# Generating a state-space kernel: whole products copied out and diagonal blocks picked by the stores; GpSimd's wave tables and first weights in a later place

**Trace summary.** The page is one execution under the profiler, slowest core; times in us unless marked ns, Lnnn a source line. Parts: engine busy times, 40 slices in busy tenths (PEclk is TensorE's granted clock), DMA queues, the critical chain, the costliest instruction groups (busy, mean ns, idle before and its releaser), DMA issues.

```text
span 2582.2 us, 45622 instructions
## 1 busy us (share of the span) xinstructions
PE 1903.1 (74%) x15954; PEld 1437.9 (56%) x15954; DVE 1671.6 (65%) x3999; ACT 1211.0 (47%) x2875; POOL 1125.1 (44%) x991
## 2 busy tenths in 40 slices
PE   0246766932999777873999978989849999497577
PEld 0223332622877656652877746777638788365364
DVE  7888867387433478876433368888855455677645
ACT  5323212412665565552655556676624344454252
POOL 8720001992465255550466314546403653242334
PEclk9868887965999988886999989999969999777799
DMA  2300000664888757764788729999947787455383
GB/s 83 83 33 0 0 1 2 234 220 180 268 253 239 218 150 195 195 180 166 244 238 248 196 78 232 235 224 225 224 157 233 228 254 211 101 155 141 105 283 102
DMA packets 390167, 439.93 MB, mean 170 GB/s; under 512 B 287920, under 2 KB 339306, under 8 KB 365452
## 3 DMA queue, kind: packets, MB, share of 16 engines
q1 hardware_dynamic: 359324, 394.98, 50.9%
q0 software_dynamic: 26304, 41.18, 8.2%
q10 hardware_dynamic: 4368, 1.57, 0.3%
HBM read 272.81 MB, written 97.73 MB: 143 GB/s over the span
## 4 chain that ended last, share of the span: by engine, by line
PE 39%; DVE 21%; DMA 10%; issue 10%; ACT 6%; POOL 5%; DVEq 4%; POOLq 2%; ACTq 2%; SPq 1%; PEld 0%; PEldq 0%
PE ps L195 8%; PE ps L1105 7%; PE ps L197 7%; PE ps L196 7%; PE ps L1122 5%; DMA residual_rows<-arena 4%; DMA arena<-arena 3%; POOL residual_rows L1230 2%; DMA arena<-normed_rows,arena 2%; DVE arena L1820 2%; ACT arena L1788 2%; PE ps L313 1%; DVE arena L1830 1%; ACTq L1792 1%; PE ps L2302 1%
## 5 line engine op out<-in xcount | busy, mean ns | idle before, releaser
L2826 POOL TENSOR_SCALAR w_raw<-w_raw 128x1024 f32<-128x1024 f32 (+5 forms) x168 | 175.8, 1102 | 669.3 <-DVEq L186 360.0
L1105 PE MATMUL ps<-arena 128*128 128x256 f16 (+3 forms) x3864 | 452.9, 261 | 4.5 <-issue 2.9
L1173 DVE TENSOR_TENSOR arena<-ps,arena 128x256 f16<-128x256 f32 (+1 forms) x506 | 193.7, 383 | 305.3 <-ACT arena L1151 303.3
L1122 PE MATMUL ps<-arena 128*128 128x256 f16 (+1 forms) x2574 | 372.9, 275 | 0.6 <-DVE arena L1173 0.2
L1105 PEld LDWEIGHTS ps<-arena 128*128 128x128 f16 (+1 forms) x3864 | 341.7, 100 | 55.7 <-issue 16.7
L195 PE MATMUL ps<-arena 77*64 77x256 f16 (+5 forms) x992 | 251.8, 286 | 125.0 <-DMA arena<-arena 32.7
L1122 PEld LDWEIGHTS ps<-arena 128*128 128x128 f16 (+1 forms) x2574 | 241.5, 98 | 40.2 <-DVE arena L1173 6.3
L2832 POOL TENSOR_TENSOR w_staged<-w_raw,w_staged 128x1024 f16<-128x1024 f32 (+3 forms) x136 | 255.7, 1896 | 12.0 <-issue 1.1
L197 PE MATMUL ps<-arena 77*64 77x256 f16 (+5 forms) x992 | 250.0, 283 | 0.0
L196 PE MATMUL ps<-arena 77*64 77x256 f16 (+5 forms) x992 | 249.6, 283 | 0.0
L1208 POOL DMA_INDIRECT arena<-normed_rows,arena x117 | 119.9, 1024 | 239.1 <-DVEq L560 108.8
(11 more groups left out here) (381 smaller groups left out, 4442.8 us busy)
## 6 DMA issues: line engine op xcount, KB each, us to landing
arena<-split_experts SPq DMA_DIRECT2D x46, 1088.0 KB, 6.7
arena<-split_experts SPq DMA_DIRECT2D x46, 1028.0 KB, 5.8
w_raw<-in_we SPq DMA_DIRECT2D x32, 1024.0 KB, 6.4
split_experts<-w_staged SPq DMA_DIRECT2D x32, 1024.0 KB, 4.7
arena<-split_experts SPq DMA_DIRECT2D x23, 1408.0 KB, 7.6
arena<-split_experts SPq DMA_DIRECT2D x23, 768.0 KB, 5.4
w_raw<-in_we SPq DMA_DIRECT2D x16, 704.0 KB, 5.1
split_experts<-w_staged SPq DMA_DIRECT2D x16, 704.0 KB, 3.8
```

What stands on the lines that cost most here:

```text
L1105: last = pe.matmul(F.up_out(t, j, g), F.wu(k, a_, g, d, j), F.xe[:, k, b_, d * w:(d + 1) * w], start=g == 0 and d == 0 and n == 0, stop=d ...
L1122: last = pe.matmul(o, F.hh[0:m, F.part(t, j), a_, q * P:(q + 1) * P], F.wd(k, b_, m, j), start=j == 0 and n == 0 and q == 0, stop=j == F.N ...
L1173: dve.tensor_tensor(F.hh[0:m, r, 1, 0:w], hf, F.hh[0:m, r, 0, 0:w], ALU.subtract).then_inc(F.s_h, 1)
L2826: pool.tensor_scalar(v, v, WSCALE, 1.0, ALU.mult, ALU.mult)
```

**Old kernel.**

| | us |
|---|---|
| median of 3 runs (lowest, highest) | 2592.95 (2584.06, 2596.91) |
| profiled execution, its own time | 2583.98 |
| its span, first to last instruction | 2582.2 |
| PE, DVE, ACT, POOL busy | 1903.1, 1671.6, 1211.0, 1125.1 |
| mean granted clock of TensorE, as a share of 2.4 GHz | 0.878 |

**Reference program.**

```
dt = exp(log_dt);  A = A_re + 1j*A_im;  C = C_re + 1j*C_im
dC = C * (exp(dt*A) - 1) / A
K[d,l] = 2 * Re( sum_n dC[d,n] * exp(dt[d]*A[d,n]*l) )
y = causal convolution of x[:,:,d] with K[d,:],  + x * D_skip[d]
```

**Modification.** The products leave PSUM as they are: ACT copies each of the eight banks whole into `sums` (128x4096, in the place of table `w`), as soon as it is full. DVE adds the skip to the first column of every 16-wide block, in one instruction over 256 columns, and the stores read the diagonal blocks out of `sums`: store e reads partitions 16e to 16e+15, and from each of the 32 groups the e-th run of 16. The block mask, the sums over blocks and the copy in `kk` are gone; `s_st` now passes from ACT to DVE and back.

POOL no longer starts with the angles. It splits context, router and biases as soon as they have landed, then waits until DVE's tables are ready (`kg.s_t`), splits pieces 0 to 2, makes the FiLM rows without their wait, then the angles, then pieces 3 and 4. ACT's four sines with their wait for the angles move from the generation into `Attn0.act_kernel`. `turns` moves from the place of `kd` to that of `kt`.

```diff
--- before.py
+++ after.py
@@ -1971,7 +1971,7 @@
                 self.e2 = ar.f32(D, 16)
                 self.v = ar.f32(D, 16)
                 self.w = ar.f32(D, 16)
-                self.kk = self.w[:, 0:32, :]
+                self.sums = self.w.rearrange("p a b -> p (a b)")
                 self.s_d = sem("kgen_dve")
                 self.s_a = sem("kgen_act")
                 self.s_t = sem("kgen_tables_ready")
@@ -2013,11 +2013,6 @@
                 step(self.y, self.y, ACT.Sin, scale=SIN_SCALE, bias=cst[:, C_PHR + 2:C_PHR + 3])
                 act.wait_ge(self.s_d, 8)
                 times(self.w, RE, ACT.Exp, 16)
-                act.wait_ge(s_ang, 1)
-                for table in (base, base0):
-                    act.activation(table[:, :, 0, :], table[:, :, 0, :], ACT.Sin, scale=SIN_SCALE, bias=quarter)
-                    act.activation(table[:, :, 1, :], table[:, :, 1, :], ACT.Sin, scale=SIN_SCALE)
-                act.drain().then_inc(s_dft, 1)
                 self.store()
 
             def dve_part(self):
@@ -2123,16 +2118,9 @@
                 for t in range(NT):
                     dve.bn_stats(st6[:, t, :], x[:, t, :])
 
-                for bk in range(8):
-                    dve.wait_ge(self.s_k, bk + 1)
-                    m = self.e2.rearrange("p a b -> p (a b)")[:, 512 * (bk % 4):512 * (bk % 4 + 1)]
-                    m4 = shaped(m, (4, 8, 16))
-                    mask = cst[:, C_MASK:C_MASK + 8].unsqueeze(1).unsqueeze(3).to_broadcast([P, 4, 8, 16])
-                    dve.tensor_tensor(m4, shaped(ps[:, bk, :], (4, 8, 16)), mask, ALU.mult)
-                    dve.drain()
-                    dve.tensor_reduce(self.kk[:, 4 * bk:4 * bk + 4, :], m4.rearrange("p g d b -> p g b d"), X, ALU.add)
-                dve.drain()
-                dve.tensor_tensor(self.kk[:, :, 0], self.kk[:, :, 0], dsk[:], ALU.add)
+                dve.wait_ge(self.s_st, 1)
+                first = self.sums.rearrange("p (g e b) -> p g e b", e=8, b=16)[:, :, :, 0]
+                dve.tensor_tensor(first, first, dsk[:].unsqueeze(2).to_broadcast([P, D // 8, 8]), ALU.add)
                 dve.drain().then_inc(self.s_st, 1)
 
             def pe_part(self):
@@ -2145,10 +2133,15 @@
                         m.then_inc(self.s_k, 1)
 
             def store(self):
-                act.wait_ge(self.s_st, 1)
+                for bk in range(8):
+                    act.wait_ge(self.s_k, bk + 1)
+                    act.activation(self.sums[:, 512 * bk:512 * (bk + 1)], ps[:, bk, :], ACT.Copy)
+                act.drain().then_inc(self.s_st, 1)
+                act.wait_ge(self.s_st, 2)
+                blocks = self.sums.rearrange("p (g e b) -> p g e b", e=8, b=16)
                 for e in range(8):
                     act.dma_start(kdram.rearrange("(g e) (a b) -> e a g b", e=8, b=16)[e],
-                                  self.kk[16 * e:16 * e + 16]).then_inc(self.s_kd, 16)
+                                  blocks[16 * e:16 * e + 16, :, e, :]).then_inc(self.s_kd, 16)
 
 
 
@@ -2165,7 +2158,7 @@
         base0 = f0w[:, 1536:2560].rearrange("p (t c f) -> p t c f", t=2, c=2)
         kd = f0w[:, 2560:3072].rearrange("p (t l) -> p t l", t=2)
         kt = f0w[:, 3072:3584].rearrange("p (t d) -> p t d", t=2)
-        turns = f0w[:, 2560:3072].rearrange("p (t f) -> p t f", t=2)
+        turns = f0w[:, 3072:3584].rearrange("p (t f) -> p t f", t=2)
         odd = f0w[:, 3584:3840]
         times_ = f0w[:, 3840:3844]
         quarter = f0w[:, 3844:3845]
@@ -2314,6 +2307,11 @@
 
             def act_kernel(self):
 
+                act.wait_ge(s_ang, 1)
+                for table in (base, base0):
+                    act.activation(table[:, :, 0, :], table[:, :, 0, :], ACT.Sin, scale=SIN_SCALE, bias=quarter)
+                    act.activation(table[:, :, 1, :], table[:, :, 1, :], ACT.Sin, scale=SIN_SCALE)
+                act.drain().then_inc(s_dft, 1)
                 act.wait_ge(self.s_kp, 1)
                 act.activation(kt.rearrange("p t d -> p (t d)"), ps[:, 7, :], ACT.Copy).then_inc(self.s_ka, 1)
                 act.wait_ge(s_wdb, 128)
@@ -2954,7 +2952,6 @@
                     pool.drain()
                 pool.drain().then_inc(s_ang, 1)
 
-            angles()
             pool.wait_ge(s_tmp, N_TMP)
 
             n_step = [0]
@@ -2989,12 +2986,13 @@
                 film_steps.append(n_step[0])
 
             split = pool_piece(pool)
+            pool.wait_ge(kg.s_t, 1)
             for step_ in STREAM:
                 if step_ is e3:
                     e3.pool_part(pool)
                 elif step_ == "film rows":
-                    pool.wait_ge(s_end[2], 1)
                     film_rows()
+                    angles()
                 elif isinstance(step_, Attn):
                     for n in BESIDE[step_]:
                         split(n)
```

**Outcome.** Run time went down by 0.76%.

The changed kernel takes 2569.44 us (median of 16 runs, 2555.71 to 2583.60), the kernel before 2588.47 (16 runs, 2581.66 to 2597.45). The ratio is 0.9924, with a 95% interval of 0.9906 to 0.9943: by that ratio 19.7 us less (14.7 to 24.3). The profiled execution took 2560.86 us, its span is 2559.1 instead of 2582.2.

The account below looks back on a forecast made before the run. DVE, slowed by POOL beside it, was taken to bound the stretch before the head loop. Terms 9.0 + 6.9 - 1.5 - 2.8 + 3.9 - 1.5 gave 14.0 us, subtracted from the median 2592.95: 2579 us, range 2566 to 2590.

Parts of the forecast that it names:

- rival (d): POOL's interference with DVE all but vanishes, tables 11 us earlier: gain 20 to 21 us, 2572; chance 0.10.
- copies instead of masks, up to the first store: Behind the tables, ACT's copies and DVE's skip replace masks and sums: first store issued 6.9 us sooner.
- first round: First head round: MLP pieces now beside it hold a few scalar and two-operand DVE instructions, loss 1.5 us (0 to 10).
- 12.0 excess, 3 stays: DVE's table arithmetic: POOL costs it 12.0 us, of which 3 remain from early splits; tables 9 us earlier.
- unchanged and twice 7.04 us: ACT's eight store issues, now picking 64-byte runs: length bounded between these two, taken as unchanged.
- rival (a): Stores issue at half the speed because reads are cut finer: +7.0 us, gain 7, 2586; chance 0.12.
- 8.9, gain 3.9: Inner norm's end, beside angles instead of MLP pieces: 8.9 us instead of 12.7, gain 3.9 (0 to 7).
- 512-wide at 0.55: POOL's angles: each 512-wide instruction priced at 0.55 us, angles ready at 134.5, or 138 with DVE's interference.
- no wait: ACT's sines in the head stage: reached at 146.6, after the angles at 138, so POOL does not delay them.
- Rival (c): POOL's angles come too late, at 175.1, and delay the loop: 12.8 us slower, 2606; chance 0.05.
- Rival (b): POOL also holds the first head round's maximum and replace instructions: up to 10 us more lost, gain 4, 2589; chance 0.11.
- 1.28 once, or in each pass ... cost nothing: Exponentials' table returning in the head loop: 1.28 us per load, covered by slack; up to 2 us if not.

Follow-up runs that it names:

- e6: Changed kernel with the angles put back at the head of POOL's list; one execution, 2574.14 us.
- e7: Changed kernel with POOL's first weights split early, while DVE builds the tables, angles still late; one execution, 2575.93 us.
- e8: Changed kernel with masks, sums and contiguous stores put back, and POOL's first weights held until the end of the generation; one execution, 2584.94 us.
- e1: Kernel before with only ACT's whole copies and the picking stores, POOL's order and sines as before; ratio 0.9971.
- e4: Kernel before with the MLP's two weight pieces split inside the loop of head steps, not beside the inner norm; one execution, 2571.98 us.
- e9: Changed kernel with a tiny exponential behind the sines, MLP pieces split in the loop, and multiplications in six of the angles' scalar instructions; ratio 0.9922.
- e10: Changed kernel with the tiny exponential and the angles' multiplications, MLP pieces left behind the angles; ratio 0.9923.
- e2: Changed kernel with masks, sums and contiguous stores put back, keeping only the new POOL order and moved sines; ratio 0.9955.
- e3: Changed kernel with one tiny exponential on ACT behind its four sines; one execution, 2562.24 us.

**Why the prediction was right, step by step, and where its sizes were off.**

The direction was right, the time inside the range, the gain larger than forecast: 14.0 us against 19.7 (14.7 to 24.3) in time and 18.0 at the mark. The time itself, 2579 against 2569.44, is off by more, as the three runs of before on record then had a median 4.5 us above that of the sixteen. The gain lies above the forecast's own 10 to 18 us and near the 20 to 21 of rival (d), but (d) did not happen: the tables came 8.9 us earlier, not 11, and there are added stalls. The steps, from the starts of the same instructions in both traces:

| step of the sum | forecast | measured |
|---|---|---|
| tables earlier | +9.0 | +8.9 |
| copies instead of masks, up to the first store | +6.9 | +7.1 |
| length of the store issues | 0 | +2.6 |
| start of the norm | -1.5 | -1.6 |
| tiles | -2.8 | -0.8 |
| inner norm and its end | +3.9 | +8.1 |
| first round | -1.5 | -2.9 |
| loop and convolution | 0 | -3.5 |
| sum | +14.0 | +17.9 |

The steps that came out better than forecast add up to about 9 us, those that came out worse to 5. That the sum was near is in part luck.

**The tables.** "12.0 excess, 3 stays" was right, and e6 and e7 show the cause rather than argue it: put either part of POOL's work back and the 256-wide instructions slow down again. That the weights alone would bring 8.4 of the 8.9 us back was not in the sum. The excess does not go by POOL's time, as the proportional estimate had it, and the trace of before shows that it goes by the kind of POOL's work. First the two-operand 256-wide instructions from 27.0 to 34.6 us, beside the angles' 512-wide scalar instructions, then from 34.8 to 51.0, beside a subtraction and the splits:

```profile
L2027 DVE TENSOR_TENSOR xT<-xT 128x256 f32<-128x256 f32 x9 | 4.8, 529 | 0.7
```

```profile
L2027 DVE TENSOR_TENSOR xT<-xT 128x256 f32<-128x256 f32 x8 | 8.3, 1042 | 0.6
```

**Masks and copies.** Right in sum: PE sets the pace, the last copy ends 0.6 us behind it, the skip is held beside POOL's splits (2.57 us, where 0.43 and a wait of 0.8 were allowed), and PE's 8.77 us instead of 9.64 made up for part of that.

**The stores.** The step that put its bounds between "unchanged and twice 7.04 us" left out the shorter side. The row of before was itself disturbed: e8 shows the same contiguous stores in 4.14 us, e1 the picked ones in 6.56. The error was to take a duration from a row without asking what else was on the queues; SP's issues from 101 to 111 us stood in the trace of before. So did the single issues, of which rival (a) says that the last ones lengthen. It is the second to the fourth (1.11, 1.27 and 1.94 us); the last four take 0.51 to 0.54, from 114.87 on, 3.4 us behind those issues of SP's. From the chain of waits of before:

```profile
112.90 1.94 ACTq L2150
114.87 0.54 ACTq L2150
```

Rival (a) had the wrong cause: finer cut reads took hardly longer with nothing of SP's beside them (4.32 against 4.14).

**The inner norm.** The term "8.9, gain 3.9" was mis-sized: the end took 4.7 us (120.10 to 124.77) instead of 12.7, and e4 shows that the MLP's pieces were the whole reason (3.7 us without anything beside it); e6 puts them back and has 12.8. I had let the angle instructions hold DVE about half as much. They hardly did, as the rows of before from 27.0 to 34.6 us could have told: beside the two-addition ones (119.95 to 127.87) DVE's small instructions ran at 0.17 us, and the longest hold was 0.4 (0.58 at 124.11). Why these hold DVE so little stays open. In e9 and e10, with multiplications in six of the eight, the same end took 7.0 us, but there the angles' subtractions lay beside it too: in e9, beside those of 122.93 to 125.65, two of DVE's instructions took 1.33 and 1.23 us.

**The angles.** "512-wide at 0.55" was wrong: half of a 1024-wide cast's price for another kind of operation. They take 1.93 (119.95, two in 3.85), and the same instructions took as long in the trace of before:

```profile
14.69 3.87 POOL L2947 TENSOR_SCALAR w_staged<-arena 128x512 f32<-128x512 f32 x2 [0.16 <-issue]
```

So the angles ended at 142.2, not 138, and ACT waited 3.33 us for POOL where "no wait" was forecast. It cost nothing by 1.1 us: the kernel was done at 152.42, DVE's scores at 153.54 (1.6 us to spare forecast). Even that is owed to another miss: without the 2.9 us by which the first round was held, next paragraph, DVE's scores would have come near 150.6 and the late angles would have been on the path. e8 shows what lies beyond: with angles at 159.8 the loop waits 12.3 us longer than DVE needs and starts at 171.04, 11.2 us behind the angles. Rival (c) allowed 12.9 from angles to loop (162 to 175), so its length is about right; its 12.8 us of loss against the kernel before did not come even there, as that one's loop starts at 175.22.

**The first round.** Maximum and replace instructions were not held: the Trainium skill's port rule (SBUF — State Buffer, "SBUF: two separate sides") left them out, and the trace agrees, beside POOL's MLP pieces, in the groups of DVE from 143 to 160 us:

```profile
L2442 DVE MATCH_REPLACE8 arena<-arena 128x77 f32<-128x77 f32 x19 | 4.0, 222 | 0.0
...
L2436 DVE MAX8 arena<-arena 128x8 f32<-128x77 f32 x16 | 2.4, 225 | 0.1
```

Their means before, with POOL at rest, are 225 and 226 ns. Rival (b) falls with it. The 2.9 us came from three instructions of the kinds that are held: 0.57 (at 133.73), 0.79 (148.77) and 2.65 (149.63), where the first round of before had 0.17, 0.17 and 0.80. Over all runs, the first round takes 25.9 us where POOL rests beside most of it (before, e1, e4, e6, e9) and 27.4 to 28.7 where the MLP's pieces lie there (e10, e7, e2, e3, the change).

**The loop.** "1.28 once, or in each pass ... cost nothing" failed: the load came in each pass, in front of the first copy, and e3, with five of these loads kept out, took 3.0 us less. The forecast looked at the slack behind the exponentials, but the load was placed ahead of the copies that DVE waits for. That wait in the second pass, before and after:

```profile
205.71 0.42 DVE L2393 TENSOR_TENSOR arena<-ps,arena 77x256 f16<-77x256 f32 x1 [0.96 <-ACT arena L2334]
```

```profile
184.16 0.42 DVE L2391 TENSOR_TENSOR arena<-ps,arena 77x256 f16<-77x256 f32 x1 [1.22 <-ACT arena L2332]
```

A later wait of DVE for PE in that pass grows from 0.3 to 0.6 us; together that is the half microsecond by which a pass is longer, though the clock may have its part in it. The upper end given, 2 us, was a little low.

**What to carry to other kernels.**

Before a duration of the old trace goes into a sum, ask what lay beside it: the store issues, the inner norm's end and the 256-wide arithmetic were all priced in a crowd, and most of this gain is crowds taken apart (8.9, 2.6 and 8.1 us), not work taken out (7.1). When an engine's early work is moved, look for the place where the other engine runs instructions that are not held by it, and count the slack of the wait that the moved work now releases; here it was 1.1 us. A sine moved in front of a loop brought a table load into each pass here; one tiny call of the loop's own function ahead of it kept it out.

**What the runs showed of the hardware that was not expected.**

- A 128x512 float32 scalar instruction of GpSimd takes 1.9 us with two additions and 0.60 with a multiplication and an addition, on the same operands (1.9 before and after the change, 0.60 in e9 and e10). The slow form held VectorE little: 0.529 us for its 256-wide two-operand instructions beside it, 1.042 beside subtractions and splits (before).
- Eight stores of 32 KB took 4.1 to 4.6 us to issue from ScalarE when nothing of SP's (4.14 in e8, 4.32 in e7) or one load (4.44 to 4.57) was issued beside them, whether they read rows of 2 KB or runs of 64 bytes, and 6.1 to 7.4 us beside SP's large loads and small stores.
- The table load that a sine ahead of a loop brings was put in front of the pass's first copy, not its first exponential, and executed in six passes (1.28 us each).
